# Criss-cross attention: the residual x copied into the result and attention's rows added to it by accumulating DMAs

### Which function is being tuned?

```python
def _gn(v, G=32, eps=1e-5): ...      # group norm, no weights

q = proj(Wq, bq); k = proj(Wk, bk); v = proj(Wv, bv)      # 1x1 convolutions of _gn(x)
e_row = einsum('bchw,bchi->bihw', q, k)
e_col = einsum('bchw,bcjw->bjhw', q, k)
e_col = where(diag, -inf, e_col)
attn  = softmax(concatenate([e_row, e_col], axis=1), axis=1)
a_row, a_col = attn[:, :w], attn[:, w:]
out = einsum('bihw,bchi->bchw', a_row, v) + einsum('bjhw,bcjw->bchw', a_col, v)
return x + out
```

### What does the change do?

x no longer passes through the feed buffers, and GpSimd no longer adds it. Instead SyncE's queue copies x to the result, DRAM to DRAM, in four DMAs of one chunk (8.4 MB) each: two after the last load of the image's x, two after the loads of the row sums' shifts. GpSimd waits for the four copies, and then issues the 16 stores of each chunk itself as accumulating DMAs (`accum_op=ALU.add`) from `acc` to the result. The feeds are then v alone. ScalarE waits at the end of a chunk until its stores have landed, and says so to VectorE by a semaphore of its own.

```diff
-        FEEDS = [("v", 1, u) for u in range(NF)]
-        for u in range(NF):
-            FEEDS += [("x", 0, u), ("v", 0, u)]
+        FEEDS = [(d, u) for d in (1, 0) for u in range(NF)]
...
+        x_rows, out_rows = (a.rearrange("b (k p) (g r) w -> b k (p g) (r w)", p=P, r=FR) for a in (x, out))
...
                 for s in range(S):
                     sp.wait_ge(att_done[s], b * KC * 2 * NT + 1)
-                sp.wait_ge(x_added, (b * KC + 1) * NG)
                 sp.dma_start(region_w[:], w_dram).then_inc(w_in, 16)
...
+                def residual(c):
+                    sp.dma_start(out_rows[b][c], x_rows[b][c]).then_inc(x_copied, 16)
+
+                for c in range(KC // 2):
+                    residual(c)
                 for d in (1, 0):
                     sp.wait_ge(join_dve, b * JOIN_DVE + (13 if d == 1 else 19))
...
+                for c in range(KC // 2, KC):
+                    residual(c)
...
-                with sp.Fori(0, KC) as c:
+                def fill(c):
                     m = b * KC + c
...
-                        if kind0 == "v":
+                        if not ago or not isinstance(c, int):
                             sp.wait_ge(att_done[last0 % S], step_done(m - ago, d0, last0))
-                        else:
-                            sp.wait_ge(x_added, (m - ago + 1) * NG + last0 + 1)
...
+                fill(0)
+                with sp.Fori(1, KC) as c:
+                    fill(c)
...
+                pool.wait_ge(x_copied, 16 * KC * (b + 1))
+                stand(pool, "pool")
                 with pool.Fori(0, KC) as c:
-                    m = b * KC + c
-                    for s in range(S):
-                        pool.wait_ge(bank_free[s], b * BANK_ALL + BANK_PROJ + BANK_SCORE + (c * 2 + 1) * NT + 1)
-                    for u in range(NG):
-                        if u % PER == 0:
-                            t = wait_feed(pool, m, "x", 0, u // PER)
-                        part = acc[:, u * R:(u + 1) * R, :].rearrange("p r w -> p (r w)")
-                        nc.gpsimd.tensor_tensor(part, part, x_feed[t][:, u % PER * PIX:(u % PER + 1) * PIX], ALU.add
-                                                ).then_inc(x_added, 1)
+                    for f in range(NF):
+                        for u in range(f * PER, (f + 1) * PER):
+                            pool.wait_ge(bank_free[u % S],
+                                         b * BANK_ALL + BANK_PROJ + BANK_SCORE + (c * 2 + 1) * NT + u // S + 2)
+                        pool.dma_start(out_chunk[b][c][:, f * FR:(f + 1) * FR, :], acc[:, f * FR:(f + 1) * FR, :],
+                                       accum_op=ALU.add).then_inc(acc_out[f % S], 16)
...
-                    for s in range(S):
-                        act.wait_ge(acc_out[s], STORED * m + 16)
                     for u in range(NG):
...
-                    for f in range(NF):
-                        for u in range(f * PER, (f + 1) * PER):
-                            act.wait_ge(bank_free[u % S],
-                                        b * BANK_ALL + BANK_PROJ + BANK_SCORE + (c * 2 + 1) * NT + u // S + 2)
-                        act.dma_start(out_chunk[b][c][:, f * FR:(f + 1) * FR, :], acc[:, f * FR:(f + 1) * FR, :]
-                                      ).then_inc(acc_out[f % S], 16)
...
+                    for s in range(S):
+                        act.wait_ge(acc_out[s], STORED * (m + 1))
+                    act.sem_inc(acc_free, 1)
...
-                for s in range(S):
-                    dve.wait_ge(acc_out[s], STORED * b * KC + 16)
+                dve.wait_ge(acc_free, b * KC + 1)
...
+                    for s in range(S):
+                        dve.wait_ge(bank_free[s], b * BANK_ALL + BANK_PROJ + BANK_SCORE + (c * 2 + 1) * NT + 1)
                     for u in range(NG):
                         s = u % S
-                        dve.wait_ge(x_added, (m + 1) * NG + u + 1)
                         dve.wait_ge(att_done[s], step_done(m, 0, u))
```

More of the change, by code:

```diff
@@ L169, in criss_cross_program @@
         v_feed = [t.rearrange("p (r t c) -> p r t c", r=FR, t=2) for t in feed]
-        x_feed = [t.bitcast(F32) for t in feed]
         banks = ctx.enter_context(nc.psum_tensor("banks", [P, S + 2, 512], F32))
@@ L232, in criss_cross_program @@
         bias_set = sem("bias_set")
-        x_added = sem("x_added")
+        acc_free = sem("acc_free")
+        x_copied = sem("x_copied")
         pace = {e: sem(f"pace_{e}") for e in ("sp", "pool", "dve", "pe")}
@@ L292, in stand, with wait_feed @@
             eng.sem_inc(pace[name], 1)
-        def wait_feed(eng, m, kind, d, u):
-            at = FEEDS.index((kind, d, u))
+        def wait_feed(eng, m, d, u):
+            at = FEEDS.index((d, u))
             t = at % FEED
@@ L375, in image @@
                 stand(sp, "sp")
-                with sp.Fori(0, KC) as c:
+                def fill(c):
                     m = b * KC + c
-                    for at, (kind, d, u) in enumerate(FEEDS):
+                    for at, (d, u) in enumerate(FEEDS):
                         t = at % FEED
                         ago = 0 if at >= FEED else 1
-                        kind0, d0, u0 = FEEDS[at - FEED] if not ago else FEEDS[t + (FEED_USES[t] - 1) * FEED]
+                        d0, u0 = FEEDS[at - FEED] if not ago else FEEDS[t + (FEED_USES[t] - 1) * FEED]
                         last0 = u0 * PER + PER - 1
-                        if kind0 == "v":
+                        if not ago or not isinstance(c, int):
                             sp.wait_ge(att_done[last0 % S], step_done(m - ago, d0, last0))
-                        else:
-                            sp.wait_ge(x_added, (m - ago + 1) * NG + last0 + 1)
                         rows = slice(u * FR, (u + 1) * FR)
[L390 to L397, removed]
+                        chunk = v_dram[:, lanes_at(c, 1)].rearrange("h a w n -> h (a w) n")
+                        src = chunk.rearrange("h w n -> w h n") if d == 0 else chunk
+                        sp.dma_start(v_feed[t].rearrange("p r t c -> p r (t c)"), src[:, rows]
+                                     ).then_inc(feed_in[t], 16)
+                fill(0)
+                with sp.Fori(1, KC) as c:
+                    fill(c)
             per_image(sp, image)
@@ L442, in image @@
                                           ).then_inc(k_low_ready, 1)
+                pool.wait_ge(x_copied, 16 * KC * (b + 1))
+                stand(pool, "pool")
                 with pool.Fori(0, KC) as c:
-                    m = b * KC + c
-                    for s in range(S):
-                        pool.wait_ge(bank_free[s], b * BANK_ALL + BANK_PROJ + BANK_SCORE + (c * 2 + 1) * NT + 1)
-                    for u in range(NG):
-                        if u % PER == 0:
-                            t = wait_feed(pool, m, "x", 0, u // PER)
-                        part = acc[:, u * R:(u + 1) * R, :].rearrange("p r w -> p (r w)")
-                        nc.gpsimd.tensor_tensor(part, part, x_feed[t][:, u % PER * PIX:(u % PER + 1) * PIX], ALU.add
-                                                ).then_inc(x_added, 1)
+                    for f in range(NF):
[4 more added lines that the diff above has]
+                                       accum_op=ALU.add).then_inc(acc_out[f % S], 16)
             for s in range(NS):
                 pool.sem_inc(parts_ready[s], 1)
-            pool.sem_inc(x_added, NG)
             per_image(pool, image)
@@ L606, in chunk @@
                             if u % PER == 0:
-                                t = wait_feed(pe, b * KC + c, "v", d, u // PER)
+                                t = wait_feed(pe, b * KC + c, d, u // PER)
                             pe.wait_ge(bank_free[s], b * BANK_ALL + BANK_PROJ + BANK_SCORE
@@ L645, in _ @@
                 act.sem_inc(p_free[s], 1)
-            for s in range(S):
-                act.sem_inc(acc_out[s], 16)
+            act.sem_inc(acc_free, 1)
             def stat_logs(b):
@@ L658, in image @@
             def image(b, more):
-                for s in range(S):
-                    act.wait_ge(acc_out[s], STORED * b * KC + 16)
                 nc.scalar.activation(scratch1, bqk_s, ACT.Exp).then_inc(table_set, 1)
@@ L763, in chunk @@
                                              bias=bv_now, scale=ATT_DOWN).then_inc(bank_free[s], 1)
-                    for f in range(NF):
-                        for u in range(f * PER, (f + 1) * PER):
-                            act.wait_ge(bank_free[u % S],
-                                        b * BANK_ALL + BANK_PROJ + BANK_SCORE + (c * 2 + 1) * NT + u // S + 2)
-                        act.dma_start(out_chunk[b][c][:, f * FR:(f + 1) * FR, :], acc[:, f * FR:(f + 1) * FR, :]
-                                      ).then_inc(acc_out[f % S], 16)
-                        if stats and f == 3 * NF // 4:
-                            stat_logs(b + 1)
-                            stat_roots(b + 1)
```

(8 more changed lines are left out.)

### What did one profiled run look like?

One profiled execution on the slowest core, in us unless ns is written; L12 is line 12 of the kernel. 1 busy time (PEld: TensorE's weight loads), 2 busy tenths in 40 slices (PEclk: granted clock), 3 DMA queues, 4 the chain that ended last, 5 costly groups with the idle time before them and its releaser, 6 DMA issues.

```text
span 3862.7 us, 75490 instructions
## 1 busy us (share of the span) xinstructions
PE 3008.3 (78%) x25884; PEld 1993.7 (52%) x25884; DVE 2048.3 (53%) x3144; ACT 1279.8 (33%) x3168; POOL 2214.6 (57%) x2068
## 2 busy tenths in 40 slices
PE   0799987656599997866669999686667999976666
PEld 0344446656444444755544444475554444466555
DVE  8666678222266668622246666852224555583222
ACT  0233337222133334722203333562222333373222
POOL 0799860444489994044459999214447998803444
PEclk9999998787799999988779999888789999988888
DMA  9677741999967772299987777059996555318999
GB/s 378 217 240 230 231 139 38 352 356 348 360 213 238 236 237 77 98 371 361 366 303 236 237 236 224 27 196 363 362 366 235 156 152 153 119 38 285 362 365 348
DMA packets 777332, 951.33 MB, mean 246 GB/s; under 512 B 29536, under 2 KB 554848, under 8 KB 776544
## 3 DMA queue, kind: packets, MB, share of 16 engines
q1 hardware_dynamic: 475120, 680.59, 52.5%
q10 hardware_dynamic: 302064, 268.74, 20.2%
HBM read 678.71 MB, written 270.53 MB: 246 GB/s over the span
## 4 chain that ended last, share of the span: by engine, by line
PE 59%; DMA 20%; DVE 7%; POOL 4%; ACT 4%; issue 3%; SPq 1%; DVEq 0%; ACTq 0%; POOLq 0%
PE banks L474 53%; DMA feed_tiles<-v_scratch 10%; DMA feed_tiles<-x_dram 5%; POOL region_c L452 4%; DVE region_b L938 3%; DMA out_dram<-region_c 2%; DMA region_a<-x_dram 2%; ACT region_c L761 2%; DVE region_c L956 2%; PE banks L499 1%; PE banks L561 1%; PE banks L562 1%; SPq L396 1%; PE banks L593 1%; PE banks L559 1%
## 5 line engine op out<-in xcount | busy, mean ns | idle before, releaser
L474 PE MATMUL banks<-region_w,region_b 128*128 128x512 f16 x6144 | 1406.5, 379 | 5.1 <-issue 5.1
L452 POOL TENSOR_TENSOR region_c<-region_c,feed_tiles 128x512 f32<-128x512 f32 x352 | 437.4, 1266 | 1165.6 <-ACT region_c L761 947.3
L474 PEld LDWEIGHTS banks<-region_w,region_b 128*128 128x128 f16 x6144 | 595.9, 98 | 716.7 <-issue 38.1
L1032 DVE SCALAR_TENSOR_TENSOR region_c<-banks,region_c 128x512 f32<-128x512 f32 x512 | 353.3, 692 | 1030.5 <-PE banks L474 584.0
L474 PE MATMUL banks<-region_a,feed_tiles 128*128 128x128 f16 x4224 | 372.8, 266 | 321.2 <-DMA feed_tiles<-v_scratch 320.5
L420 POOL TENSOR_SCALAR region_b<-region_b,vectors 128x512 f32<-128x512 f32 x496 | 564.2, 1149 | 25.7 <-POOL region_b L415 25.7
L695 ACT ACTIVATE region_b<-banks 128x512 f16<-128x512 f32 x512 | 306.9, 599 | 818.1 <-PE banks L474 818.1
L908 DVE SCALAR_TENSOR_TENSOR region_b<-banks,region_b 128x512 f16<-128x512 f32 x512 | 352.5, 688 | 407.3 <-ACT region_b L695 403.3
L474 PE MATMUL banks<-region_b,region_w 128*128 128x128 f16 (+1 forms) x3840 | 514.4, 294 | 67.8 <-DVE region_b L873 44.9
L424 POOL TENSOR_TENSOR region_b<-region_b 128x512 f16<-128x512 f32 x496 | 559.9, 1160 | 10.4
L415 POOL TENSOR_SCALAR region_b<-region_b,vectors 128x512 f16<-128x512 f32 x496 | 375.0, 770 | 296.6 <-DMA region_b<-x_dram 154.2
(11 more groups left out here) (119 smaller groups left out, 3673.7 us busy)
## 6 DMA issues: line engine op xcount, KB each, us to landing
region_b<-x_dram SPq DMA_DIRECT2D x224, 1024.0 KB, 7.6
feed_tiles<-v_scratch SPq DMA_DIRECT2D x336, 512.0 KB, 7.8
v_scratch<-region_b ACTq DMA_DIRECT2D x128, 1024.0 KB, 8.8
out_dram<-region_c ACTq DMA_DIRECT2D x256, 512.0 KB, 6.4
region_w<-v_scratch SPq DMA_DIRECT2D x176, 512.0 KB, 7.7
feed_tiles<-x_dram SPq DMA_DIRECT2D x176, 512.0 KB, 9.2
region_w<-x_dram SPq DMA_DIRECT2D x80, 512.0 KB, 8.6
region_a<-x_dram SPq DMA_DIRECT2D x16, 2048.0 KB, 15.3
```

The lines of the kernel that those rows point to most:

```text
L452: nc.gpsimd.tensor_tensor(part, part, x_feed[t][:, u % PER * PIX:(u % PER + 1) * PIX], ALU.add).then_inc(x_added, 1)
L474: last = pe.matmul(dst, left[a](k), right[c](k), start=(at == 0), stop=(at == len(passes) - 1))
L1032: nc.vector.scalar_tensor_tensor(out=part, in0=bank4[:, s].rearrange("p (r n) -> p r n", r=R), scalar=ATT_DOWN, in1=part, op0=ALU.mult, op ...
```

### How long did it take before?

| | |
|---|---|
| median of 3 runs | 3860.85 us (3860.81 to 3869.48) |
| the profiled execution's own time | 3864.48 us |
| its span in the profile | 3862.7 us |
| PE busy | 3008.3 us (78%) |
| DVE busy | 2048.3 us (53%) |
| ACT busy | 1279.8 us (33%) |
| POOL busy | 2214.6 us (57%) |
| HBM read, written | 678.71 MB, 270.53 MB: 246 GB/s over the span |
| x and v into the feed buffers, and the stores | 256 issues each of x, of v for the rows and of v for the columns, and 256 stores, 512 KB each |
| GpSimd's add of x (L452) | 512 of them, 437.4 + 198.9 us |
| VectorE's add of the row products (L1032) | 512 of them, 353.3 us |

### Faster or slower?

Change in run time: +4.8%.

| | before | after |
|---|---|---|
| median | 3862.13 us (3860.81 to 3869.48) | 4048.68 us (4043.15 to 4061.63) |
| the profiled execution's own time | 3864.48 us | 4043.15 us |
| its span in the profile | 3862.7 us | 4041.1 us |
| mean granted clock of TensorE | 0.906 | 0.865 |

The ratio is 1.0484, with a 95% interval of 1.0455 to 1.0512: the change made the kernel slower by 187 us.

What follows compares the result with a forecast made beforehand. Transfers, not adds, were taken to bound attention's row half, which would keep its 64.60 us; only the longer landing of stores counted, 16 x 6 = 96 us, so 3861 + 96 = 3957 us, range 3700 to 4350 us.

Steps and rivals of the forecast that it cites:

- The step that failed: Between projection and attention: the moved copies of x fit DMA's idle stretch, costing 0 to 10 us per image.
- The sum of bytes: Copies of x: four of 8.4 MB per image, 88 us at 382 GB/s.
- the idle stretch: Where the copies of x go: at least 90 us in which DMA moves 1 to 36 GB/s.
- an accumulating store is two streams' work: Attention's row half: the accumulating DMA's read of the result costs the engines what reading x did.
- the row half keeps its time: Attention's row half: still three streams, 25.2 MB per chunk, so its 64.60 us stay.
- the case in which the added read is free: Row half, added read nearly free: 16.8 MB in 44 us, saving 330 us, about 3530 us; faster by over 0.3%: 0.27.
- The wait for the last stores: After a chunk's last add: landing takes 12 to 13 us, not 6.35 us; some 6 us more per chunk, 96 us.

### Why was the forecast right in its direction and its range, and which terms were mis-sized?

- **Direction and range held, the size was half.** 3957 us was forecast, 96 us slower, with a range of 3700 to 4350 us; 4049 us was measured, 187 us slower. The range is wide, and most of the 187 us came from a stall that the forecast did not have; without it the kernel was still 45 us slower than before.
- **The main cause of the outcome is where the first two copies of x are issued.** They go out at 522.50 us in the first image, when the last load of x has been issued but ScalarE still has stores of v to make, and 16.8 MB of copies run beside those. One issue of a v store took 39.21 us and landings up to 57.4 us (at most 0.419 and 10.4 us before), and ScalarE waited 174.2 us in four waits, one per image. The stretch from projection to attention grew by 37.3, 38.1, 38.1 and 34.0 us, 148 of the 178 us between the profiled spans. With these two copies held back until the v stores had landed, and nothing else altered, the kernel took 3908.26 us, 140 us less. With the copies added to the kernel before and its own stores kept, it took 4015.24 us, 152 us more than without them.
- **The step that failed** is the one on the copies. The forecast fitted 88 us of copies into at least 90 us of idle DMA time, took 0 to 10 us per image for what might meet the first feeds, and put nothing for them into its sum. The sum of bytes was right, and the idle stretch was there: with the copies held back they ran at a DMA share of 0.89 and 0.78 under VectorE's work. But the forecast asked what runs when the copies end, and not what still runs when they begin. When SyncE has issued its last load of x, ScalarE has three stores of v still to issue, and nothing holds the copies back. The term measured 34 to 38 us per image.
- **That an accumulating store is two streams' work was right; that the row half keeps its time was so only roughly.** The stores of the first image's third chunk took the 16 engines 43.0 us accumulating and 21.0 us plain. The row half, from ScalarE's last copy of a chunk's column products to VectorE's last add of its row products, took 64.1 us on the mean of 16 chunks before and 59.9 us after; the forecast had left it at its old value, and so missed a gain of 67 us. With the stores left plain, which leaves x out of the result, it was 43.3 us, and the kernel took 3725.35 us: the 323 us between are 20.2 us per chunk, and the forecast had put 20.6 us on the case in which the added read is free. The Trainium skill, page "Collectives: The Full Stack", section "The bandwidth ceiling: the fold count and why AG ≠ RS ≠ AR", says of the reduce step of a ring that it is dearer than a copy for its two source reads and not for the add, and that both reads go through the same ring; the ratio here, for stores from SBUF and without a ring, is 43.0 / 21.0 = 2.05, which agrees.
- **The wait for the last stores was sized well.** The forecast put the landing at 12 to 13 us instead of 6.35 us, 6 us more per chunk and 96 us in all. From VectorE's last add to ScalarE's first copy of the next chunk's column products it took 6.8 us before and 13.5 us after (means of 12, from 11.0 to 16.5 us after), 80.6 us in all, and 13.6 us more came at the ends of the images: 94 us. The reason was only in part the one given: with plain stores from GpSimd this wait was 10.5 us, so of its 6.7 us of growth 3.7 us came without accumulating. The terms together are then 94 for this wait, -67 for the row half and 148 for the copies, 175 of the 178 us between the spans, where the forecast had 96, 0 and 0.
- **Where the rest sits is only partly settled.** With the two copies held back, 42 us between the profiled spans were left: 14 us between projection and attention, for which no run shows a cause, and 27 us in attention, where the same two terms as in the changed kernel stand against each other (60.0 us for the row half, 13.7 us from the last add to the next chunk). Why the row half became shorter, and what makes up the 3.7 us, was not tried.

### What carries over to other kernels?

Before a large copy is put where DMA looks idle, read on every queue what is still to be issued at that moment, and not only the mean share of the stretch: two copies of 8.4 MB issued at 522.50 and not at 556.16 us of the first image, and likewise in the others, cost 140 us in all. A DMA that adds to its destination counts as two transfers where the DMA engines are the limit, so moving an add from an engine with slack (GpSimd here) into the store buys nothing by itself: without the stall this change still cost 45 us. Holding a bulk copy back with a wait on a semaphore that the kernel already has comes before making its pieces smaller, which here left the time at 4046 us.

### What did the runs show of the hardware that was not expected?

- Two queues share the DMA engines by packets and not by bytes: 192 packets of one against 192 of the other, and 2143 against 2142, in 34 us. A store in packets of 0.5 KB got 0.10 MB through beside packets of 64 KB, and 1.09 MB beside packets of 4 KB. The Trainium skill, page "DMA: Bandwidth & Descriptors", section "SWDGE vs HWDGE vs iDMA", says that an engine goes round its internal queues in turn and changes only between packets; these counts agree.
- The issue itself of a DMA can hold its engine: 39.21 us for the v store behind packets of 64 KB, 4.62 us behind packets of 4 KB, 0.38 us with the engines free. SyncE's issues of v into the feeds took up to 18.01 us beside the accumulating stores, up to 7.76 us with the stores left plain, and up to 3.23 us in the kernel before. What in the queue is full then, no row shows.
- SyncE's 8.4 MB copies from DRAM to DRAM went out in 2048 packets of 65,536 bytes, 3.1 us each on the mean; no other packet of the changed kernel is over 16,384 bytes. The second pair of an image, with little beside it, moved its 16.8 MB in 52.8 us in the first image (658.3 to 711.1 us).
